# Four graph layers on one core: edge rows loaded by SyncE, ten of eighteen edge one-hots made by GpSimd

## The chip, the cores and the metric

The kernel runs on one core of a Trainium2 chip. Its engines are TensorE (PE, with its weight loads as PEld), VectorE (DVE), ScalarE (ACT), GpSimd (POOL) and SyncE (SP); each has its own instruction queue, and they meet only at semaphores. The metric is the device time in microseconds (us) of one execution, the median of several; less is better.

## The reference

Four graph layers follow each other, each with a residual and a layer norm, on 6250 nodes with 128 features and 106250 edges sorted by destination. Only the first layer is touched by the change. It sums the feature rows of a node's incoming edges, divides by their number, and sends the node's row and the mean through a small network:

```python
summed = segment_sum(edge_attr, col, num_segments=n)
cnt = segment_sum(ones(edges), col, num_segments=n)
agg = summed / maximum(cnt, 1.0)[:, None]
h = concatenate([x, agg], axis=1) @ W1 + b1
h = (h - mu) * rsqrt(var + 1e-05) * gamma + beta
h = where(h >= 0, h, prelu_a[0] * h)
return h @ W2 + b2        # then x = layernorm(x + that)
```

## The kernel before

The nodes are cut into NW = 49 windows (the change calls them blocks) of 128. The edges of a window are a stretch of K = 18 times 128 edges, beginning at `first_i[w]`; `ea[:, w % 2, k, :]` is the k-th 128 x 128 tile of their features, in two buffers. The sum over edges is a product: for each k VectorE makes a one-hot tile `oh[:, w % 2, k, :]`, which has a 1 where the edge's destination in the window (`dloc`) equals the column number (`iota_f`), and TensorE multiplies `ea` by it and adds the 18 products up in PSUM (`l0_features`, line 1698).

The first stage (about 225 to 880 us of the span) does three things at once, skewed by one window each. For window w it makes the edge sums and the dense count matrix between window w and all others (the adjacency, used by later stages); for window e = w - 1 it makes the hidden layer; for window f = w - 2 it makes the output and its norm. The counts go in 32 blocks: VectorE makes two kinds of bf16 one-hots for them in four batches each (`lo_onehots`, line 1145, and `comb_onehots`, line 1151; called lo0 to lo3 and comb0 to comb3 here), TensorE multiplies them (line 1718), and ScalarE copies each eight-bank set of four blocks out of PSUM (`count_blocks`, line 789, eight per window, q0 to q7).

The order of the work is written out by hand on each engine:
- TensorE: blocks 0 to 3; the hidden products of e (lines 1724 to 1726); blocks 4 to 7; the output of f (lines 1692 to 1694); blocks 8 to 15; features k = 0 to 10 of w; blocks 16 to 23; the turn of e's hidden rows (1684, 1685); blocks 24 to 31; features k = 11 to 17, after which `s_edge` counts; the turn of the x rows (1688).
- VectorE: lo0, comb0, the turned hidden rows of f (1140), lo1, comb1, the 18 one-hots of w in one instruction (line 1062), then the steps of f's end (1094, 1097, 1100, 1103, 1072, 1084, 1087) and of e's hidden norm (1123, 1126, 1129, 1132, 1075) between lo2, comb2, lo3 and comb3.
- ScalarE: three copies for the hidden products (802, 805, 806); q0; a copy of the product (815); the load of the edge rows of window w + 1 (`load_edges`: a wait on `s_edge`, a register load of `first_i`, line 772, and the DMA, line 773); q1 to q3; two roots (783, 779); q4, q5; four hidden halves (796, 797); the copy of x (826); q6, q7.
- GpSimd: one store of the finished rows per window (`store_z`, line 694). Before the stage it issues 98 gathers (line 675).
- SyncE: the store of the counts of w (`store_adjacency`, line 552), then a wait for its landing, which frees the count buffer.

`s_edge` starts at CREDIT = 2, so that a wait for w + 1 means that the features of window w - 2 are summed, whose buffers w will use.

Of the kernel before, what the change touches and what calls it, by code (L numbers as in the profile page):

```python
# [26 lines left out]
N, E, D = 6250, 106250, 128  # L27
P = 128
# [3 lines left out]
K = 18  # L32
# [10 lines left out]
TILES8 = [(a, min(a + 8, K)) for a in range(0, K, 8)]  # L43
NT = len(TILES8)
CREDIT = 2
L1_STEPS = 3


# [157 lines left out]
def build(nc, A, out):  # L206
    ctx = ExitStack()
    with ctx:
# [3 lines left out]
        def sem(name):  # L212
            return ctx.enter_context(nc.semaphore(name))
# [240 lines left out]

        s_zst = [sem(f"z_rows_stored{t}") for t in range(L1_STEPS)]; s_zg = [sem(f"z_rows_gathered{i}") for i in range(2)]
        s_kvst = [sem(f"kv_rows_stored{i}") for i in range(2)]
        s_oh16 = sem("sparse_onehot_ready")
        s_ap = [sem(f"piece_loaded{i}") for i in range(2)]; s_psum = sem("piece_summed"); s_pacc = sem("piece_accumulated")
        s_tl = [sem(f"tail_piece_loaded{i}") for i in range(TRING)]; s_tsum = sem("tail_summed"); s_tacc = sem("tail_accumulated")
# [37 lines left out]
        def at_window(t, w):  # L497
            return t[:, bass.ds(w.v, 1), :].rearrange("p a d -> p (a d)")
# [16 lines left out]
        def _(sp):  # L515
# [28 lines left out]
            windows(sp, 0, load_window)  # L544

            def usual_case():
                sp.wait_ge(s_dloc, 1)
                sp.dma_start(drow_tab.rearrange("w (p k) -> p w k", p=P), dloc16[:, :, :]).then_inc(s_drowst, 16)

                def store_adjacency(w, G):  # L550
                    sp.wait_ge(s_evac, (w.v + 1) * (WB // EV) + CREDIT)
                    sp.dma_start(adj[bass.ds(w.v, 1), :, :, :].rearrange("a p w n -> p (a w n)"),
                                 abuf[:, w.mod(2), :, :].rearrange("p w n -> p (w n)")).then_inc(s_ab, 16)
                    sp.wait_ge(s_ab, (w.v + 1) * 16)
                    sp.sem_inc(s_abf, 1)
                windows(sp, 0, store_adjacency)

                def store_kv(e):
                    sp.wait_ge(s_store, e + 1)
                    sp.dma_start(kv_tab[e * P:(e + 1) * P, :], store[:, e % 2, :]).then_inc(s_kvst[e % 2], 16)  # L560
                stored = 0
                sp.wait_ge(s_edge, NW + CREDIT)
                for d, (t, w) in enumerate(DENSE):
                    if d >= 3:
                        sp.wait_ge(s_fagg, summed(*DENSE[d - 3]))
                        if DENSE[d - 3][0] == L1_STEPS - 1:
                            while stored <= DENSE[d - 3][1] - 2:
                                store_kv(stored)
                                stored += 1
                    sp.dma_start(aslot[:, d % 3, :, :].rearrange("p w n -> p (w n)"),  # L570
                                 adj[w, :, :, :].rearrange("p w n -> p (w n)")).then_inc(s_a[d % 3], 16)

                def load_dst_row(w):
                    sp.wait_ge(s_ohT, w.v + 1)
                    sp.dma_start(drow[:, w.mod(2), :],
                                 drow_tab[bass.ds(w.v, 1), :].to_broadcast([P, CHUNK])).then_inc(s_drow[w.mod(2)], 16)

                def load_piece(c, g):
                    n = W(c.i, DG * c.rest + g, DG * c.unroll)
                    k = group_windows(g)  # L580
                    sp.wait_ge(s_psum, c.v * (DG + 1) + (g + 2 if g >= 2 else g + 1))
                    sp.dma_start(piece[:, n.mod(2), 0:k, :, :].rearrange("p w s n -> p w (s n)"),
                                 adj[CHUNK_W * g:CHUNK_W * g + k, :, bass.ds(c.v * CHUNK_W, CHUNK_W), :]
                                 .rearrange("w p s n -> p w (s n)")).then_inc(s_ap[n.mod(2)], 16)

                def load_attention(w, e, c, j, ahead):
                    if ahead == 2:
                        load_dst_row(w.plus(2))
                    if c is not None:
                        for g in PARTS_OF[j]:  # L590
                            if g < DG:
                                load_piece(c, g)
                sp.wait_ge(s_drowst, 16)
                load_dst_row(W(0, 0, 0))
                load_dst_row(W(0, 1, 0))
                for e in range(stored, NW):
                    store_kv(e)
                attention(sp, load_attention)
                for g in range(DG):
                    k = group_windows(g)  # L600
                    if g == 0:
                        sp.wait_ge(s_agg, NW - 1 + CREDIT)
                    if g == 3:
                        sp.wait_ge(s_agg, NW + CREDIT)
                    if g >= TRING:
                        sp.wait_ge(s_tsum, g - TRING + 1)
                    sp.dma_start(tpiece[g % TRING][:, 0:k, :, :].rearrange("p w s n -> p w (s n)"),
                                 adj[CHUNK_W * g:CHUNK_W * g + k, :, NW - TAIL:NW, :]
                                 .rearrange("w p s n -> p w (s n)")).then_inc(s_tl[g % TRING], 16)
                for g in range(DG):  # L610
                    k = group_windows(g)
                    sp.wait_ge(s_norm, min(CHUNK_W * (g + 1), NW))
                    if k == CHUNK_W:
                        sp.dma_start(out[CHUNK_W * g * P:CHUNK_W * (g + 1) * P, :].rearrange("(w p) d -> p w d", p=P),
                                     X[:, CHUNK_W * g:CHUNK_W * (g + 1), :]).then_inc(s_outst, 16)
                    else:
                        sp.dma_start(out[(NW - 1) * P:N, :], X[0:LAST, NW - 1, :]).then_inc(s_outst, 16)
                sp.wait_ge(s_outst, 16 * DG)
# [26 lines left out]
        def _(pool):  # L645
# [42 lines left out]
                windows(pool, phase, store_window)  # L688

            def usual_case():  # L690
                def store_z(w, G):
                    pool.wait_ge(s_z, w.v + 1)
                    pool.sem_inc(s_spare, 1)
                    pool.dma_start(z_tab[0][bass.ds(w.v * P, P), :], zp[0][:, bass.ds(w.v, 1), :].rearrange("p a d -> p (a d)")).then_inc(s_zst[0], 16)  # L694
                windows(pool, 0, store_z)
                for n, (t, w) in enumerate(GATHERED):
                    if w == SPARSE_OF[t][0]:
                        pool.wait_ge(s_zst[t], 16 * NW)
# [51 lines left out]
        def _(act):  # L750
# [16 lines left out]
            copy(l3_m[:, :], psA[:, 0:D]).then_inc(s_foldc, 1)  # L767
            copy(l3_v[:, :], psA[:, D:2 * D]).then_inc(s_foldc, 1)

            def load_edges(w):  # L770
                act.wait_ge(s_edge, w.v + 1)
                first = act.value_load(first_i[0:1, bass.ds(w.v, 1)], min_val=0, max_val=E - CHUNK)  # L772
                act.dma_start(ea[:, w.mod(2), :, :].rearrange("p k d -> p (k d)"),
                              A["edge_attr_128"][bass.ds(first, CHUNK), :].rearrange("(p k) d -> p (k d)", p=P)
                              ).then_inc(s_ea[w.mod(2)], 16)

            def hidden_std(n):
                act.wait_ge(s_var, n)
                nc.scalar.activation(std_h[:, :], mv_h[:, 1:2], ACT.Sqrt, bias=eps_t[:, :]).then_inc(s_std, 1)
# [19 lines left out]
            def l0(w, e, f, summed=True):  # L799
# [12 lines left out]
                for q in range(WB // EV):  # L812
                    if e is not None and q == 1:
                        act.wait_ge(s_mm, e.v + 1)
                        copy(hneg, psA[:, D2:2 * D2]).then_inc(s_xw, 1)
                    if w is not None and q == 1 and (w.unroll or w.rest < NW - 1):
                        load_edges(w.plus(1))
                    if f is not None and q == 4:
                        std_of(f.v * 2 + 2)
                    if e is not None and q == 4:  # L820
                        hidden_std(e.v * 2 + 1)
                    if e is not None and q == 6:
                        hidden_halves(e)
                    if w is not None:
                        if q == 6:
                            copy(xs[:, :], at_window(X, w)).then_inc(s_xs, 1)
                        count_blocks(w, q)
# [65 lines left out]
                std_of(VAR3 + w.v + 1)  # L893

            def usual_case():
                load_edges(W(0, 0, 0))
                skewed_twice(act, l0, lambda: copy_tables(1))
                for t in range(1, L1_STEPS):
                    for w in range(NW):
# [43 lines left out]
        def _(dve):  # L943
# [116 lines left out]

            def onehot(w, numbers):
                return V.tensor_tensor(
                    oh[:, w.mod(2), :, :], at_window(dloc, w).unsqueeze(2).to_broadcast([P, K, P]),
                    numbers.unsqueeze(1).to_broadcast([P, K, P]), ALU.is_equal)

            def onehot_l2(w):
                return V.tensor_tensor(
# [548 lines left out]
        def _(pe):  # L1616
# [78 lines left out]

            def l0_features(w, a, b):
                for k in range(a, b):
                    m = mm(acc[:, w.mod(2), 0:P], ea[:, w.mod(2), k, :], oh[:, w.mod(2), k, :], start=(k == 0), stop=(k == K - 1))  # L1698
                if b == K:
                    m.then_inc(s_edge, 1)  # L1700
# [319 lines left out]
```

## Time and profile before

| | |
|---|---|
| median of three runs | 2880.45 us (2879.47 to 2881.59) |
| the profiled execution | 2874.24 us, of which the span is 2872.5 us |
| busy, share of the span | PE 82%, PEld 65%, DVE 69%, ACT 36%, POOL 52% |
| granted TensorE clock, mean | 0.979 |
| first stage, 300 to 850 us | DVE 503.18, PE 431.20, ACT 377.66, POOL 23.22 us busy in 550 us |

The last line is the one that matters here. The shares of the whole span mix stages with other limits: GpSimd's 52% are nearly all gathers of the later stages, and in the first stage it does one store per window. The chain of waits of the stage says what the time is made of; busy shares alone don't. A "q" behind an engine's name (ACTq, SPq) marks its sequencer: register loads and DMA issues, which aren't counted as busy but take the engine's queue all the same.

### The profile page before, as it was taken

How to read it: one execution, taken by the hardware profiler on the slowest of the kernel's cores; microseconds unless marked ns; L12 is line 12 of the kernel's file. 1: busy time of each engine (PE TensorE's matmuls, PEld its weight loads, DVE VectorE, ACT ScalarE, POOL GpSimd, SP SyncE). 2: the span in 40 equal slices, each digit the busy share in tenths (PEclk: the TensorE clock that was granted, in tenths of full speed). 3: DMA queues.
4: the chain of work that ended last, by engine and by line, in shares of the span. 5: the costliest groups of instructions: out<-in, count | busy, mean ns of one | idle time of the engine just before them, and what ended most of it. 6: DMA issues, size and time to landing. Idle time of an engine off the chain costs nothing.

```text
span 2872.5 us, 50209 instructions
## 1 busy us (share of the span) xinstructions
PE 2348.0 (82%) x18212; PEld 1875.4 (65%) x18212; DVE 1984.7 (69%) x3882; ACT 1022.2 (36%) x1659; POOL 1506.5 (52%) x1546
## 2 busy tenths in 40 slices
PE   7786777777778999999999945778778777787887
PEld 6685666666667888888777735555555555555554
DVE  8897999999993443444555556777777777777775
ACT  0004666666661000000111134444444444444434
POOL 1282000000005774774777557777777777777740
PEclk9999999999999999999999967999999999999998
DMA  3015565565558998998777734666666666666663
GB/s 86 7 23 147 213 237 219 219 234 214 227 221 308 341 339 319 328 346 317 273 255 265 248 103 130 207 202 204 198 204 196 198 203 203 207 197 205 197 188 114
DMA packets 248463, 613.41 MB, mean 214 GB/s; under 512 B 66956, under 2 KB 176614, under 8 KB 220784
## 3 DMA queue, kind: packets, MB, share of 16 engines
q1 hardware_dynamic: 164160, 391.07, 39.5%
q0 software_dynamic: 62976, 155.91, 17.7%
q10 hardware_dynamic: 21168, 64.23, 6.3%
q8 instruction: 109, 1.79, 0.2%
q14 instruction: 50, 0.41, 0.0%
HBM read 512.91 MB, written 99.02 MB: 213 GB/s over the span
## 4 chain that ended last, share of the span: by engine, by line
PE 46%; ACT 20%; DVE 12%; issue 9%; POOL 6%; DMA 4%; ACTq 3%; DVEq 0%; SPq 0%; POOLq 0%
PE acc L1758 18%; PE pair L1812 7%; ACT r_l L845 6%; DVE sc L1308 4%; PE acc L1698 4%; ACT r_zq L789 4%; PE pair L1829 4%; POOL r_oh L702 4%; PE psA L1636 3%; ACT r_l L847 3%; POOL r_rows L713 3%; DVE r_rows L1306 2%; ACTq L772 2%; PE pair L1718 2%; PE pair L1848 1%
## 5 line engine op out<-in xcount | busy, mean ns | idle before, releaser
L713 POOL DMA_INDIRECT r_rows<-kv_tab,idx_cur x882 | 837.2, 949 | 302.0 <-issue 300.5
L1758 PE MATMUL acc<-r_zq,r_rows 128*128 128x256 f16 x5733 | 656.8, 273 | 8.2 <-DMA r_rows<-adj 4.4
L702 POOL DMA_INDIRECT r_oh<-z_tab,src_all x540 | 528.6, 979 | 226.0 <-issue 165.9
L1758 PEld LDWEIGHTS acc<-r_zq,r_rows 128*128 128x128 bf16 x5733 | 563.1, 98 | 88.8 <-issue 15.2
L1812 PE MATMUL pair<-r_zq,r_l 128*128 128x128 f32 x1764 | 237.5, 289 | 161.2 <-DVE r_rows L1306 90.9
L1829 PE MATMUL pair<-r_oh,r_w 128*128 128x512 bf16 (+1 forms) x1716 | 365.3, 368 | 0.0
L789 ACT CAST r_zq<-pair 128x784 bf16<-128x784 f32 x392 | 306.1, 837 | 163.5 <-PE pair L1718 162.9
L694 POOL DMA_DIRECT2D z_tab<-r_zq x49 | 26.5, 542 | 614.3 <-DVE r_zq L1087 614.3
L1812 PEld LDWEIGHTS pair<-r_zq,r_l 128*128 128x128 f32 x1764 | 214.8, 197 | 194.6 <-DVE r_rows L1306 111.1
L1886 PE MATMUL acc<-r_rows,r_oh 128*128 128x136 f32 x1764 | 226.4, 289 | 85.7 <-DVE r_rows L1320 85.7
L1886 PEld LDWEIGHTS acc<-r_rows,r_oh 128*128 128x128 f32 x1764 | 218.1, 198 | 106.8 <-issue 106.6
L1829 PEld LDWEIGHTS pair<-r_oh,r_w 128*128 128x128 bf16 x1716 | 163.9, 98 | 171.0 <-issue 2.2
L1718 PE MATMUL pair<-r_rows 128*128 128x196 bf16 x1568 | 188.9, 252 | 105.8 <-ACT r_zq L789 62.3
L1718 PEld LDWEIGHTS pair<-r_rows 128*128 128x128 bf16 x1568 | 129.1, 98 | 151.2 <-ACT r_zq L789 78.4
L1698 PE MATMUL acc<-r_oh,r_rows 128*128 128x128 f32 x1764 | 219.2, 279 | 9.0 <-DMA r_rows<-in_edge_attr 9.0
L833 ACT COPY xT<-psB 128x128 f32<-128x128 f32 x49 | 13.0, 266 | 600.0 <-PE psB L1789 600.0
L1237 DVE TENSOR_SCALAR yb<-acc,nin 128x128 f32<-128x128 f32 x98 | 34.4, 351 | 272.9 <-PE acc L1758 272.9
L845 ACT ACTIVATE r_l<-r_tab,minus_p 128x2304 f32<-128x2304 f16 x49 | 219.9, 4488 | 0.0
L1698 PEld LDWEIGHTS acc<-r_oh,r_rows 128*128 128x128 f32 x1764 | 208.8, 195 | 9.4 <-issue 9.3
L1306 DVE TENSOR_TENSOR r_rows<-r_rows,pair 128x512 f32<-128x512 f32 (+1 forms) x245 | 146.6, 630 | 69.9 <-PE pair L1812 41.1
L859 ACT ACTIVATE acc<-sc 128x144 f32<-128x144 f32 x49 | 14.4, 294 | 505.4 <-DVE sc L1311 505.4
L1151 DVE TENSOR_TENSOR r_rows<-r_tab 128x1568 bf16<-128x1568 bf16 x196 | 188.6, 962 | 0.0
(229 smaller groups left out, 3480.1 us busy)
## 6 DMA issues: line engine op xcount, KB each, us to landing
r_rows<-adj SPq DMA_DIRECT2D x117, 1568.0 KB
adj<-r_zq SPq DMA_DIRECT2D x49, 1568.0 KB, 5.4
r_oh<-adj SPq DMA_DIRECT2D x132, 512.0 KB, 4.3
r_rows<-in_edge_attr ACTq DMA_DIRECT2D x49, 1152.0 KB, 5.6
r_tab<-drow_tab SPq DMA_DIRECT2D x49, 576.0 KB, 4.3
r_rows<-kv_tab,idx_cur POOLq DMA_INDIRECT x882, 2.8
r_oh<-z_tab,src_all POOLq DMA_INDIRECT x540
r_rows<-adj SPq DMA_DIRECT2D x12, 640.0 KB, 4.5
```

The costliest lines, as they stand in the source:

```text
L702: pool.indirect_dma_start(zrows[:, n % 2, k, :], None, z_tab[t], bass.IndirectOffsetOnAxis(ap=src_all[:, w, k:k + 1], axis=0)).then_inc(s_ ...
L713: pool.indirect_dma_start(rows[:, w.mod(2), k * D2:(k + 1) * D2], None, kv_tab, bass.IndirectOffsetOnAxis(ap=idx_cur[:, w.mod(2), k:k + 1] ...
L789: copy(v, c.rearrange("p b (w n) -> p b w n", n=BN)).then_inc(s_evac, 1)
L845: nc.scalar.activation(ohT[:, :, :], drow[:, w.mod(2), :].rearrange("p (e k) -> p k e", k=K), ACT.Abs, bias=minus_p[:, :]).then_inc(s_dist, 1)
L1151: V.tensor_tensor(coh[:, q * QB // 2:(q + 1) * QB // 2, :, :], comb_t[:, bass.ds(at, QB)].rearrange("p (b t) -> p b t", t=2).unsqueeze(2). ...
L1306: V.tensor_tensor(kv[:, a:b, 0:D], kv[:, a:b, 0:D], qe, ALU.mult).then_inc(s_prod, 1)
L1698: m = mm(acc[:, w.mod(2), 0:P], ea[:, w.mod(2), k, :], oh[:, w.mod(2), k, :], start=(k == 0), stop=(k == K - 1))
L1718: m = mm(pair[(b // EV) % 2][:, b // 2 % 2, at:at + BW], loh[:, b // 2, :, b % 2], coh[:, b // 2, :, b % 2], start=True, stop=True)
L1758: m = mm(acc[:, G % 2, 0:D2], lhs, rhs, start=(s == 0), stop=(s == steps - 1))
L1812: m = mm(pair[0][:, (w.mod(2) + g) % 2, at:at + D], ohT[:, k, :], at_window(Q, w), start=True, stop=True)
L1829: m = mm(pair[1][:, g % 2, 0:k * P].rearrange("p (w n) -> p w n", n=P), part, piece[:, n.mod(2), 0:k, s, :], start=(s == 0 and i == 0), st ...
L1886: m = mm(acc[:, 0, 0:D + H], oh[:, 0, k, :], r, start=(k == 0), stop=(k == K - 1))
```

## The change

Three edits belong together. The load of the edge rows leaves ScalarE and goes to SyncE, where it stands between the store of the counts of w and the wait for that store's landing, and fetches window w + 2; the loads of windows 0 and 1 stand ahead of the store of `drow_tab`. The one-hots k = 8 to 17 are made by GpSimd with one `tensor_scalar` of 128 x 128 each; VectorE keeps k = 0 to 7 in one instruction. TensorE waits ahead of k = 8 for ten counts of a new semaphore per window. GpSimd's row store moves behind the ten one-hots, as its loop is written out.

```diff
+KD = 8
+        s_ohp = sem("l0_late_onehots_ready")
 # SyncE
+                def load_edges(v):
+                    first = sp.value_load(first_i[0:1, bass.ds(v.v, 1)], min_val=0, max_val=E - CHUNK)
+                    sp.dma_start(ea[:, v.mod(2), :, :]..., A["edge_attr_128"][bass.ds(first, CHUNK), :]...
+                                 ).then_inc(s_ea[v.mod(2)], 16)
+                sp.wait_ge(s_hmm, 2 * HSTEPS)
+                load_edges(W(0, 0, 0))
+                load_edges(W(0, 1, 0))
                 sp.wait_ge(s_dloc, 1)
                 sp.dma_start(drow_tab..., dloc16[:, :, :]).then_inc(s_drowst, 16)
...
                     sp.dma_start(adj[bass.ds(w.v, 1), :, :, :]..., abuf[:, w.mod(2), :, :]...).then_inc(s_ab, 16)
+                    if more:
+                        sp.wait_ge(s_edge, w.v + 1 + CREDIT)
+                        load_edges(w.plus(2))
                     sp.wait_ge(s_ab, (w.v + 1) * 16)
                     sp.sem_inc(s_abf, 1)
 # GpSimd
+                pool.wait_ge(s_dloc, 1)
+                pool.wait_ge(s_rep, 3)
+                for w in range(NW + 3):
+                    if w < NW:
+                        pool.wait_ge(s_edge, w + 1)
+                        for k in range(KD, K):
+                            nc.gpsimd.tensor_scalar(oh[:, w % 2, k, :], iota_f[:, :], dloc[:, w, k:k + 1], None, ALU.is_equal).then_inc(s_ohp, 1)
+                    if w >= 3:
+                        pool.wait_ge(s_z, w - 2)
+                        pool.dma_start(z_tab[0][(w - 3) * P:(w - 2) * P, :], zp[0][:, w - 3, :]).then_inc(s_zst[0], 16)
 # ScalarE
-                    if w is not None and q == 1 and (w.unroll or w.rest < NW - 1):
-                        load_edges(w.plus(1))
...
-                load_edges(W(0, 0, 0))
 # VectorE
-                    oh[:, w.mod(2), :, :], at_window(dloc, w).unsqueeze(2).to_broadcast([P, K, P]),
-                    numbers.unsqueeze(1).to_broadcast([P, K, P]), ALU.is_equal)
+                    oh[:, w.mod(2), 0:KD, :], at_window(dloc, w)[:, 0:KD].unsqueeze(2).to_broadcast([P, KD, P]),
+                    numbers.unsqueeze(1).to_broadcast([P, KD, P]), ALU.is_equal)
 # TensorE
                 for k in range(a, b):
+                    if k == KD:
+                        pe.wait_ge(s_ohp, (w.v + 1) * (K - KD))
                     m = mm(acc[:, w.mod(2), 0:P], ea[:, w.mod(2), k, :], oh[:, w.mod(2), k, :], start=(k == 0), stop=(k == K - 1))
```

## Rows read from the trace of the kernel before

**Rows 1.** Stretch of the stage: us, busy by engine (instructions), clock, DMA share, GB/s

```profile
300.00:850.00 550.00, 431.20 (x3499) 356.75 (x3498) 503.18 (x949) 377.66 (x820) 23.22 (x43) 1.00 0.59 224
```

**Rows 2.** Chain that ended last, 300 to 850 by line, one window's pieces: start, us, what

```profile
by line: ACT r_zq L789 20.0%; PE acc L1698 19.7%; issue 11.5%; ACTq L772 8.2%; PE pair L1718 7.0%; PE psA L1724 5.5%; PE psA L1726 5.0%; ACT r_l L796 4.6%; ACT r_l L797 3.6%; ACTq L773 3.3%; ACT xT L802 2.6%; ACT xs L826 2.0%; PE psA L1725 
...
513.41 0.87 ACTq L772
```

**Rows 3.** Timeline of VectorE, one window: start, us, engine, line, operation, [idle before <- releaser]

```profile
511.51 2.55 DVE L1062 TENSOR_TENSOR r_oh<-r_dst,iota_f 128x2304 f32<-128x2304 f32 x1
514.42 0.29 DVE L1094 TENSOR_TENSOR yb<-psB,X 128x128 f32<-128x128 f32 x1 [0.35 <-PE psB L1694]
...
515.55 0.67 DVE L1145 TENSOR_TENSOR r_rows<-r_tab 128x1024 bf16<-128x1024 bf16 x1
...
517.60 0.16 DVE L1103 RECIPROCAL rstd<-std 128x1 f32<-128x1 f32 x1 [0.36 <-ACT std L783]
...
519.75 0.97 DVE L1151 TENSOR_TENSOR r_rows<-r_tab 128x1568 bf16<-128x1568 bf16 x1
...
522.76 0.69 DVE L1145 TENSOR_TENSOR r_rows<-r_tab 128x1024 bf16<-128x1024 bf16 x1
...
524.25 2.55 DVE L1062 TENSOR_TENSOR r_oh<-r_dst,iota_f 128x2304 f32<-128x2304 f32 x1
```

**Rows 4.** Timeline of TensorE, the same window

```profile
511.76 0.70 PE L1724 MATMUL psA<-r_l,xT 128*128 128x256 f32 x2 [0.62 <-ACT r_st L806]
...
520.78 0.88 PE L1718 MATMUL pair<-r_rows 128*128 128x196 bf16 x8 [0.86 <-DVE r_rows L1151]
521.50 1.75 PE L1698 MATMUL acc<-r_oh,r_rows 128*128 128x128 f32 x14
523.08 0.27 PE L1688 MATMUL psB<-ident,xs 128*128 128x128 f32 x1
```

**Rows 5.** Timeline of ScalarE, the same window

```profile
515.13 2.24 ACT L789 CAST r_zq<-pair 128x784 bf16<-128x784 f32 x3 [1.42 <-PE pair L1718]
...
522.37 1.57 ACT L789 CAST r_zq<-pair 128x784 bf16<-128x784 f32 x2
523.78 0.33 ACT L802 COPY xT<-psB 128x128 f32<-128x128 f32 x1
...
524.10 0.35 ACT L806 COPY r_st<-acc 128x128 f32 x1
```

**Rows 6.** Line 1062, whole run: duration ns min/median/max, first and last start us

```profile
L1062 DVE TENSOR_TENSOR r_oh<-r_dst,iota_f x49: 2548/2551/2555, 225.2 to 855.9; 128x2304 f32<-128x2304 f32 x49
```

**Rows 7.** Timelines of GpSimd and VectorE, first 13 us

```profile
7.88 0.29 POOL L655 TENSOR_SCALAR_AFFINE_SELECT ident<-ident 128x128 f32<-128x128 f32 x1 [0.16 <-POOL empty L653]
...
9.03 1.52 POOL L668 IOTA r_tab<- 128x256 bf16 x1
10.52 2.23 POOL L669 IOTA r_tab<- 128x392 bf16 x1
...
8.97 3.87 DVE L953 CAST ident<-ident 128x128 bf16<-128x128 f32 x1 [7.50 <-POOL bbase L665]
```

**Rows 8.** Timeline at the stage's start, gathers of GpSimd beside VectorE

```profile
225.56 3.05 POOL L675 DMA_INDIRECT r_st<-edge_tab,row_i  x1 [0.30 <-issue]
...
228.32 0.97 DVE L1151 TENSOR_TENSOR r_rows<-r_tab 128x1568 bf16<-128x1568 bf16 x1
...
228.91 1.19 POOL L675 DMA_INDIRECT r_st<-edge_tab,row_i  x1 [0.30 <-issue]
...
238.56 0.93 POOL L675 DMA_INDIRECT r_st<-edge_tab,row_i  x1 [0.30 <-issue]
```

**Rows 9.** Timeline of TensorE there, its first features

```profile
239.04 4.09 PE L1698 MATMUL acc<-r_oh,r_rows 128*128 128x128 f32 x22 [8.97 <-DMA r_rows<-in_edge_attr]
```

**Rows 10.** DMA issues, whole run: KB each, median us from issue to landing

```profile
adj<-r_zq SPq DMA_DIRECT2D x49, 1568.0 KB, 5.4
...
r_rows<-in_edge_attr ACTq DMA_DIRECT2D x49, 1152.0 KB, 5.6
```

More of the change, by code:

```diff
@@ L546, in usual_case, with store_adjacency @@
             def usual_case():
+                def load_edges(v):
+                    first = sp.value_load(first_i[0:1, bass.ds(v.v, 1)], min_val=0, max_val=E - CHUNK)
+                    sp.dma_start(ea[:, v.mod(2), :, :].rearrange("p k d -> p (k d)"),
+                                 A["edge_attr_128"][bass.ds(first, CHUNK), :].rearrange("(p k) d -> p (k d)", p=P)
+                                 ).then_inc(s_ea[v.mod(2)], 16)
+                sp.wait_ge(s_hmm, 2 * HSTEPS)
+                load_edges(W(0, 0, 0))
+                load_edges(W(0, 1, 0))
                 sp.wait_ge(s_dloc, 1)
                 sp.dma_start(drow_tab.rearrange("w (p k) -> p w k", p=P), dloc16[:, :, :]).then_inc(s_drowst, 16)
-                def store_adjacency(w, G):
+                def store_adjacency(w, more=True):
                     sp.wait_ge(s_evac, (w.v + 1) * (WB // EV) + CREDIT)
@@ L553, in store_adjacency @@
                                  abuf[:, w.mod(2), :, :].rearrange("p w n -> p (w n)")).then_inc(s_ab, 16)
+                    if more:
+                        sp.wait_ge(s_edge, w.v + 1 + CREDIT)
+                        load_edges(w.plus(2))
                     sp.wait_ge(s_ab, (w.v + 1) * 16)
                     sp.sem_inc(s_abf, 1)
-                windows(sp, 0, store_adjacency)
+                with sp.Fori(0, (NW - 3) // 2) as i:
+                    for h in range(2):
+                        store_adjacency(W(i, h, 2))
+                store_adjacency(W(0, NW - 3, 0))
+                store_adjacency(W(0, NW - 2, 0), False)
+                store_adjacency(W(0, NW - 1, 0), False)
                 def store_kv(e):
@@ L690, in usual_case @@
             def usual_case():
[L691 to L695, printed above, removed]
+                pool.wait_ge(s_dloc, 1)
[8 more added lines that the diff above has]
+                        pool.dma_start(z_tab[0][(w - 3) * P:(w - 2) * P, :], zp[0][:, w - 3, :]).then_inc(s_zst[0], 16)
                 for n, (t, w) in enumerate(GATHERED):
@@ L768, in _ @@
             copy(l3_v[:, :], psA[:, D:2 * D]).then_inc(s_foldc, 1)
[L770 to L775, printed above, removed]
             def hidden_std(n):
```

## The prediction

> **What bounds the kernel now.** The edits touch the first stage only, so I read that stage and leave the shares of the whole span aside. First the busy times of 300 to 850 us [rows 1]: VectorE works 503.18 of 550 us, 91%, which makes it look like the limit. Then the chain of waits over the same stretch [rows 2]: VectorE is not among its large shares. It runs through TensorE's features, ScalarE's copies, and ScalarE's sequencer: 8.2% on the register load of line 772 and 3.3% on the DMA issue of line 773. So two things are nearly equally late, and only one window of the timeline tells them apart. Two starts of line 1062 lie 524.25 - 511.51 = 12.74 us apart [rows 3]: that is the period. The stage has 49 of them [rows 6]; from the third window on they are regular, which makes 46 x 12.74 us.
>
> Three rings can set a period. The reader can close each by following one engine until it waits.
> - VectorE alone: its two waits in the window are 0.35 and 0.36 us [rows 3], so it has 12.03 us of work in 12.74.
> - ScalarE and TensorE: ScalarE's q1 starts 1.42 us late [rows 5], since the edge load stands ahead of it, with a register load of 0.87 [rows 2], a wait and the issue. This ring is what the chain shows, 12.74 us. Without those 1.42 it is 11.3.
> - A mixed ring, which no single view names. From the start of line 1094 at 514.42 VectorE goes to the end of comb3 at 520.72 [rows 3], 6.30 us. TensorE then needs until 523.35 for blocks 24 to 31, the last features and the turn of x [rows 4], 2.63. ScalarE starts its copies 0.43 later, because q6 and q7 end only at 523.94 [rows 5]; free, it would start about 0.10 later. Copies to line 1724: 524.10 + 0.35 - 523.78 = 0.67, and 0.05 for the hop. From line 1724 at 511.76 [rows 4] to line 1094 at 514.42 [rows 3]: 2.66. Sum 6.30 + 2.63 + 0.43 + 0.72 + 2.66 = 12.74.
>
> **The change part by part.**
>
> **The edge load leaves ScalarE.** The ScalarE ring falls by 1.4 to 11.3 us. In the mixed ring the 0.36 us that line 1103 waits for the root [rows 3] go, as the root stands behind q1 to q3 on ScalarE; and 0.33 of the 0.43 ahead of the copies go, as q4 to q7 come earlier. The mixed ring becomes 5.94 + 2.63 + 0.10 + 0.72 + 2.66 = **12.05 us**, and it is now the latest. That is a gain of 0.69 per window, 46 x 0.69 = 32 us. On SyncE the load has a wait for `s_edge` of w ahead of it, and behind it stands the release of the count buffer, which waits for the store's landing anyway, 5.4 us after its issue [rows 10]. The features end in the same window's last 2 us, so the release isn't later. The rows for w + 2 are issued more than a period before TensorE wants them, and landed in 5.6 us so far [rows 10]: covered, even if they queue behind a 5.4 us store. Cost nothing; without that cover it would be the excess over about 14 us.
>
> **The one-hots leave VectorE.** The instruction takes 2.55 us for 18 x 128 columns [rows 6]; 8 x 128 columns at the same rate with the same start cost take about 1.22. VectorE's work falls by 1.33 to 10.7 us. But in the mixed ring line 1062 isn't contained: VectorE comes from comb3 to the end of line 1062 in 520.72 to 526.80, 6.08 us, and line 1094 may start 12.05 - 5.94 = 6.11 us after comb3. So this edit by itself buys a slack of 1.3 us in front of line 1094 and no time.
>
> **The one-hots on GpSimd.** No row shows GpSimd's `tensor_scalar`. The nearest is its affine select on the same 128 x 128 f32 tile, 0.29 us [rows 7]; I take 0.29, with nothing (an operation all beside VectorE's) and twice that, 0.58, as ends, because the select too reads and writes a whole tile but does not read a scalar per partition. Ten make 2.9 us of a 12 us period: TensorE's new wait at k = 8 is met a whole window early, since the work may begin when window w - 2 is summed. Behind the ten stands the row store, whose data come only with line 1087, about 5 us after line 1094, by when the ten are done. As far as the queues go, the cost is nothing.
>
> What it costs VectorE is the question. GpSimd's gathers show that it and VectorE get in each other's way: one that started 0.31 us into line 1062 (225.25 to 227.80) took 3.05 us, and ended 0.81 after that instruction; one beside line 1151 (to 229.29) took 1.19 and ended 0.81 after it; undisturbed it takes 0.93 [rows 8]. So GpSimd waits for the running VectorE instruction and gets in right behind it. The other direction has one row: a VectorE cast of a 128 x 128 tile that started at 8.97 ended at 12.84, just behind two GpSimd iotas that filled 9.03 to 12.75 [rows 7]. The Trainium skill (SBUF — State Buffer, "SBUF: two separate sides") speaks against this change: it calls the shared port pair an exclusive lock, held for a whole instruction, so that the later engine fully blocks. By that rule, the rows of the gathers and of the cast agree, and each GpSimd one-hot is a stop of VectorE unless VectorE is idle or in an instruction that needs no second port.
>
> I count it with turns taken, one instruction each, as rows 8 show for GpSimd. Times are from the end of comb3. The features end at 523.25 [rows 4], 2.53. lo1 runs to 2.73 [rows 3]; GpSimd's first goes in to 3.02, comb1 to 3.99, the second to 4.28, the eight one-hots to 5.50. From there to lo2, which starts 1.13 after line 1094 [rows 3], at 7.24, VectorE waits or works from PSUM or on one tile: six more go in free. The last two stop comb2 for 0.21 and lo3 for 0.12. The two early stops fall into the slack. Period 12.05 + 0.33 = **12.4 us**.
>
> **The start.** SyncE issues the first rows once the second histogram is summed, ahead of everything that now delays them, so I let the 8.97 us that TensorE waits for them [rows 9] go. But GpSimd is in its gathers until 239.49 [rows 8], then needs a branch and 2.9 us, so k = 8 comes at about 243.4 to 244.5 where the features ended at 243.13 [rows 9]. Between 2 us less (shorter gathers beside a shorter line 1062) and 2 more; I take 1 more.
>
> **Sum.** 46 x (12.74 - 12.4) = 15.6 less, 1 more: 14.6. The profiled execution took 2874.24, so it would take about 2860; the median of the runs is 2880.45, 6.2 above it, so the forecast is **2866 us**. Without any stop it is 2880.45 - 32 - 2 = 2846.
>
> **The rivals.**
> - **GpSimd keeps the port for all ten.** They stand in its queue with no wait between them, and the cast in rows 7 was passed over once between two iotas. Then comb1 starts at 2.73 + 2.9 = 5.63, the eight one-hots end 0.88 + 1.22 later at 7.73, and line 1094 is 7.73 - 6.11 = 1.62 late: period 13.67, 46 x 0.93 = 43 slower, 2923 us. It decides from 0.2 us of held port per operation (2.73 + 2.0 + 2.10 is 0.7 behind 6.11, all that the ScalarE edit gives). For it: the cast. Against: it is one row, of a cast behind iotas and not of a product of two tiles; and in rows 8 the turns alternate.
> - **The operation costs 0.58.** With turns taken, only three fit before lo2, and six stop lo2, comb2, lo3 and what follows by 0.4 to 0.5 each, some 2.9 us: period 14.95, 46 x 2.2, about 2980 us. Nothing in the rows speaks for a doubled price but the scalar read.
> - **Gain and stops cancel.** Alternating at 0.35 to 0.4 us, or ten in a row at 0.2: period 12.65 to 12.85, 2875 to 2886 us.
> - **The change doesn't do what it says**: the rows land late on SyncE, or TensorE waits at k = 8. That needs 14 us of landing or more than 1.2 us per one-hot; I give it no chance of its own.
>
> **How the numbers follow.** A measurement of this kernel can tell about 0.2%, 5.8 us, from no change. Turns taken at 0.29 or less, 2846 to 2874: 0.48, and below that 0.02. Cancelled: 0.13. GpSimd keeps the port, 2887 to 2925: 0.28. Doubled price: 0.09. So faster 0.50, same 0.13, slower 0.37. The forecast alone would have 2846 to 2874; as cases of both signs hold much, the range is 2846 to 2925 and leaves out 0.11.
>
> **What would show it.** Right: q1 right behind line 815; no wait ahead of line 1103; line 1062 near 1.22 us; VectorE waiting about 0.6 us ahead of line 1094 for line 1694; GpSimd's one-hots in the stretch between the last features and lo2, most of them near 0.3 us apart; period 12.4. Wrong: comb1 or line 1062 that starts only behind the tenth one-hot, or lo2 and comb2 with longer times than before; a wait of TensorE on GpSimd ahead of line 1698; any wait on the edge rows. If VectorE's instructions aren't lengthened at all, the period should be 12.05.

## The result, and the profile after

| | median | lowest to highest |
|---|---|---|
| before | 2880.84 us | 2879.47 to 2881.59 |
| after | 2836.56 us | 2835.70 to 2840.84 |

The changed kernel takes 0.985 of the time before, 95% interval 0.9833 to 0.9867: 44.3 us less. The forecast was 14.6 us less, and its range ended at 2846 us. So the direction was right and the size was not: the gain is three times the forecast.

Most of it lies in the first stage. The first product of the next stage starts at 838.5 us instead of 881.0, 42.5 us earlier. In the line's rows below (duration min/median/max, first and last start), the first is of the kernel before, the second of the one after. Lines of the kernel after lie 14 to 17 further down: 1076 is the old 1062, 1108 the old 1094, 1117 the old 1103, 1159 and 1165 the old 1145 and 1151, 1714 the old 1698, 806 the old 789. The stages behind, which the change leaves alone, took 1991.5 us in the profiled execution of the kernel before and 2000.7 in that of the kernel after, so these two executions as a whole lie only 33.4 us apart; in the profiled executions of the runs below they take 1992 to 2000. The first stage is therefore measured by its end.

```profile
L1758 PE MATMUL acc<-r_zq,r_rows x5733: 272/273/417, 881.0 to 1655.9; 128*128 128x256 f16 x198
```

```profile
L1774 PE MATMUL acc<-r_zq,r_rows x5733: 269/273/421, 838.5 to 1623.5; 128*128 128x256 f16 x198
```

Busy times of the stretch from 300 to 800 us, as in [rows 1]; VectorE fell from 91% to 87% and GpSimd rose from 4% to 86%. Below it the chain of waits of the same stretch by line, as in [rows 2].

```profile
300.00:800.00 500.00, 415.79 (x3417) 350.00 (x3415) 435.69 (x933) 381.69 (x802) 428.78 (x466) 1.00 0.65 241
```

```profile
by line: issue 18.9%; PE acc L1714 13.3%; DVE r_rows L1165 11.0%; PE pair L1734 10.3%; PE psA L1740 5.9%; PE psA L1742 5.3%; DVE stats_h L1140 3.5%; ACT r_st L823 2.5%; DVE r_zq L1098 2.4%; PE psB L1706 2.1%; PE psB L1707 1.9%; PE psA L1741
```

ScalarE's register load and DMA issue are gone from the chain, and VectorE's comb one-hots (line 1165), which had no large share, hold 11.0%. That is the mixed ring of the prediction. The timeline of VectorE over one window answers to [rows 3]:

```profile
507.76 1.21 DVE L1076 TENSOR_TENSOR r_oh<-r_dst,iota_f 128x1024 f32<-128x1024 f32 x1
510.35 0.29 DVE L1108 TENSOR_TENSOR yb<-psB,X 128x128 f32<-128x128 f32 x1 [1.38 <-PE psB L1708]
...
511.48 0.68 DVE L1159 TENSOR_TENSOR r_rows<-r_tab 128x1024 bf16<-128x1024 bf16 x1
...
512.23 0.99 DVE L1165 TENSOR_TENSOR r_rows<-r_tab 128x1568 bf16<-128x1568 bf16 x1
513.13 0.15 DVE L1117 RECIPROCAL rstd<-std 128x1 f32<-128x1 f32 x1
513.21 0.78 DVE L1159 TENSOR_TENSOR r_rows<-r_tab 128x1024 bf16<-128x1024 bf16 x1
...
515.24 0.97 DVE L1165 TENSOR_TENSOR r_rows<-r_tab 128x1568 bf16<-128x1568 bf16 x1
516.12 0.78 DVE L1159 TENSOR_TENSOR r_rows<-r_tab 128x1024 bf16<-128x1024 bf16 x1
...
519.59 1.21 DVE L1076 TENSOR_TENSOR r_oh<-r_dst,iota_f 128x1024 f32<-128x1024 f32 x1
```

The period is 519.59 - 507.76 = 11.83 us instead of 12.74, and 46 x 0.91 = 41.9 us. The 18 one-hots that took 2.55 us are eight that take 1.21, and VectorE waits 1.38 us behind them: it has time to spare there. The wait ahead of line 1117 is gone. Two of the four lo batches take 0.78 us instead of 0.68, and comb2 (line 1165 at 512.23) takes 0.99 instead of 0.94; no other instruction of this window is longer by more than 0.02. On ScalarE q1 (line 806) now starts where the copy ahead of it ends, without the 1.42 us of [rows 5]:

```profile
509.26 0.37 ACT L832 COPY r_l<-psA 128x256 f32<-128x256 f32 x1 [0.91 <-PE psA L1742]
509.62 0.81 ACT L806 CAST r_zq<-pair 128x784 bf16<-128x784 f32 x1
```

GpSimd's one-hots one by one, in the same window:

```profile
506.99 2.36 POOL L716 TENSOR_SCALAR r_oh<-iota_f,r_dst 128x128 f32<-128x128 f32 x1 [1.70 <-PE acc L1714]
509.35 0.60 POOL L716 TENSOR_SCALAR r_oh<-iota_f,r_dst 128x128 f32<-128x128 f32 x1
...
511.67 0.95 POOL L716 TENSOR_SCALAR r_oh<-iota_f,r_dst 128x128 f32<-128x128 f32 x1
512.60 1.08 POOL L716 TENSOR_SCALAR r_oh<-iota_f,r_dst 128x128 f32<-128x128 f32 x1
513.66 0.80 POOL L716 TENSOR_SCALAR r_oh<-iota_f,r_dst 128x128 f32<-128x128 f32 x1
...
515.19 1.40 POOL L716 TENSOR_SCALAR r_oh<-iota_f,r_dst 128x128 f32<-128x128 f32 x1
516.54 0.59 POOL L719 DMA_DIRECT2D z_tab<-r_zq  x1
```

The first lasts through two VectorE instructions, line 1165 (506.87 to 507.83) and line 1076 (507.76 to 508.97), and ends 0.38 after them. The next four, beside VectorE's idle time and its steps on PSUM and on one tile, take 0.59 or 0.60. Of the last five, four end 0.38 to 0.47 after a lo or comb batch of VectorE that ran beside them (the one of 513.66 at 514.46, line 1159 at 513.99). So it is mostly GpSimd that pays: the ten take 9.6 us, not the 2.9 of the prediction. The ten still end inside the window, and the chain does not run through them.

The start of the stage, TensorE and then GpSimd, answers to [rows 8] and [rows 9]:

```profile
229.19 2.05 PE L1714 MATMUL acc<-r_oh,r_rows 128*128 128x128 f32 x16
242.81 1.65 PE L1714 MATMUL acc<-r_oh,r_rows 128*128 128x128 f32 x6 [11.57 <-POOL r_oh L716]
```

```profile
235.97 0.93 POOL L694 DMA_INDIRECT r_st<-edge_tab,row_i  x1 [0.30 <-issue]
236.93 11.60 POOL L716 TENSOR_SCALAR r_oh<-iota_f,r_dst 128x128 f32<-128x128 f32 x20
```

The 8.97 us that TensorE waited for the first edge rows are gone, but it waits 11.57 us for GpSimd, whose gathers end at 236.9 and whose first ten one-hots take 5.8 us more.

### The profile page after: what moved, and what is told of

It reads as the page before. It is cut to its first block, busy times and chain, and to the rows that moved or that the text cites. A ratio compares the mean times of both kernels' runs of the same rounds, so it can differ in the third digit from the quotient of the medians.

```text
span 2839.2 us, 50537 instructions
## 1 busy us (share of the span) xinstructions
PE 2347.9 (83%) x18212; PEld 1880.7 (66%) x18212; DVE 1918.1 (68%) x3882; ACT 1034.4 (36%) x1658; POOL 1961.1 (69%) x2036
## 4 chain that ended last, share of the span: by engine, by line
PE 39%; DVE 17%; POOL 15%; ACT 13%; issue 11%; DMA 4%; DVEq 1%; ACTq 0%; POOLq 0%; SPq 0%
PE acc L1774 11%; POOL r_oh L726 9%; PE pair L1828 7%; ACT r_l L860 6%; DVE sc L1322 4%; PE pair L1845 4%; POOL r_st L694 3%; PE acc L1714 3%; ACT r_l L862 3%; POOL r_rows L737 3%; DVE r_rows L1165 2%; PE pair L1734 2%; DVE r_rows L1320 2%; PE psA L1650 2%; PE pair L1864 1%
## 5 line engine op out<-in xcount | busy, mean ns | idle before, releaser
L716 POOL TENSOR_SCALAR r_oh<-iota_f,r_dst 128x128 f32<-128x128 f32 x490 | 458.7, 950 | 90.5 <-PE acc L1714 90.5
L1734 PE MATMUL pair<-r_rows 128*128 128x196 bf16 x1568 | 180.8, 252 | 58.0 <-DVE r_rows L1165 53.6
L874 ACT ACTIVATE acc<-sc 128x144 f32<-128x144 f32 x49 | 14.4, 294 | 506.3 <-DVE sc L1325 506.3
```

What stands on the lines that cost most here:

```text
L716: nc.gpsimd.tensor_scalar(oh[:, w % 2, k, :], iota_f[:, :], dloc[:, w, k:k + 1], None, ALU.is_equal).then_inc(s_ohp, 1)
L1734: m = mm(pair[(b // EV) % 2][:, b // 2 % 2, at:at + BW], loh[:, b // 2, :, b % 2], coh[:, b // 2, :, b % 2], start=True, stop=True)
```

## The experiments

What was open: how much each edit brings, why the mixed ring is shorter than its sum, what GpSimd really costs VectorE, and what the start is worth. The medians are of four runs, of ten for the one-hots alone; the ratio is to the kernel before, timed beside them. The period is that of one window, where windows differ by more than 0.1 us their mean from the fourth on.

| run | median | ratio, 95% interval | period |
|---|---|---|---|
| the change | 2836.56 | 0.985 [0.9833, 0.9867] | 11.83 |
| load move alone | 2819.40 | 0.9785 [0.9769, 0.9802] | 11.68 |
| one-hots alone | 2881.03 | 0.9996 [0.9986, 1.0005] | 12.74 |
| six on GpSimd | 2832.69 | 0.9833 [0.9817, 0.985] | 11.84 |
| fourteen on GpSimd | 2899.45 | 1.0062 [1.0045, 1.0079] | 13.03, mean |
| third batch early | 2812.40 | 0.9768 [0.9752, 0.9784] | 11.30 |
| load move alone, third batch early | 2843.77 | 0.9875 [0.9858, 0.9891] | 12.18, mean |
| zeros written instead | 2827.94 | one run | 11.68 |
| first windows on VectorE | 2824.56 | 0.9812 [0.9795, 0.9828] | 11.83 |
| both, ten on GpSimd | 2803.72 | 0.9732 [0.9716, 0.9749] | 11.30 |
| both, eight on GpSimd | 2801.21 | 0.972 [0.9703, 0.9736] | 11.30 |
| both, six on GpSimd | 2805.06 | 0.9732 [0.9716, 0.9748] | 11.30 |

**The load move alone.** With KD = 18 VectorE makes all one-hots, GpSimd none, and TensorE has no wait ahead of them.

```diff
-KD = 8
+KD = 18
```

> Only the edge rows move to SyncE; VectorE makes all 18 one-hots. Ring theory (the period is set by the mixed ring through line 1094, comb3, the last features, ScalarE's copies and the hidden products; the one-hots aren't in it): the period falls from 12.74 to about 12.05, where VectorE's 12.03 us of work is just behind, so about 2848 us (2844 to 2856). Rival, VectorE's work sets the period: nothing changes on VectorE, so 12.7 and 2875 to 2881 us.

It is faster than the whole change by 17 us and below both forecasts. VectorE's timeline of one window, with all 18 one-hots:

```profile
506.00 2.55 DVE L1076 TENSOR_TENSOR r_oh<-r_dst,iota_f 128x2304 f32<-128x2304 f32 x1
508.70 0.29 DVE L1108 TENSOR_TENSOR yb<-psB,X 128x128 f32<-128x128 f32 x1
...
510.42 0.17 DVE L1114 BATCH_NORM_AGGREGATE mv<-stats 128x2 f32<-128x6 f32 x1
510.51 0.15 DVE L1143 BATCH_NORM_AGGREGATE mv_h<-stats_h 128x2 f32<-128x6 f32 x1
510.57 0.94 DVE L1165 TENSOR_TENSOR r_rows<-r_tab 128x1568 bf16<-128x1568 bf16 x1
511.43 0.15 DVE L1117 RECIPROCAL rstd<-std 128x1 f32<-128x1 f32 x1
511.50 0.67 DVE L1159 TENSOR_TENSOR r_rows<-r_tab 128x1024 bf16<-128x1024 bf16 x1
...
513.42 0.97 DVE L1165 TENSOR_TENSOR r_rows<-r_tab 128x1568 bf16<-128x1568 bf16 x1
...
517.68 2.55 DVE L1076 TENSOR_TENSOR r_oh<-r_dst,iota_f 128x2304 f32<-128x2304 f32 x1
```

The period is 11.68 us with VectorE doing all its old work, so neither the 12.05 of the mixed ring nor the 12.03 of VectorE alone was a bound. The chain of waits has the shares of the whole change (comb one-hots 11.1%, features 13.6%): the mixed ring binds here too, only a shorter one. From line 1108 to the end of comb3 (line 1165 at 513.42) it is 513.42 + 0.97 - 508.70 = 5.69 us, where the prediction had 5.94. Before, the same stretch had this row behind the root of [rows 3]:

```profile
517.80 0.69 DVE L1145 TENSOR_TENSOR r_rows<-r_tab 128x1024 bf16<-128x1024 bf16 x1
```

From the root's start to that lo3 it was 517.80 - 517.60 = 0.20 us; without a wait it is 511.50 - 511.43 = 0.07. From line 1094 (now 1108) to the root it was 517.60 - 514.42 = 3.18 and is 511.43 - 508.70 = 2.73. The wait of 0.36 us, once gone, gives back 0.45 + 0.13, and 0.03 further on: neighbours that don't wait start before the one ahead has ended. TensorE's first features run without a wait:

```profile
229.41 4.10 PE L1714 MATMUL acc<-r_oh,r_rows 128*128 128x128 f32 x22
```

**The one-hots alone.**

The GpSimd, VectorE and TensorE parts of the change go into the kernel before, and the load of the edge rows stays on ScalarE, behind q0, as these lines of it have it:

```python
                    if w is not None and q == 1 and (w.unroll or w.rest < NW - 1):
                        load_edges(w.plus(1))
```

> Only the ten one-hots move to GpSimd; the edge load stays on ScalarE. Ring theory: the ring of ScalarE and TensorE with the edge load in it stays at 12.6 to 12.7, so 2874 to 2881 us. Rival, VectorE's work sets the period: 1.33 us less per window, period 11.4 to 11.8, 2820 to 2840 us.

No change in ten runs. ScalarE's timeline has the DMA issue and the 1.42 us ahead of q1 (line 796 here) as before:

```profile
505.06 2.24 ACT L796 CAST r_zq<-pair 128x784 bf16<-128x784 f32 x3 [1.44 <-PE pair L1727]
...
517.33 0.36 ACTq L780 DMA_DIRECT2D r_rows<-in_edge_attr  x1
517.80 0.81 ACT L796 CAST r_zq<-pair 128x784 bf16<-128x784 f32 x1 [1.42 <-PE pair L1727]
```

VectorE gets 1.3 us lighter and waits 1.69 us for line 1701 instead. So a busy share of 91% was not the limit.

**Six and fourteen on GpSimd.**

```diff
-KD = 8
+KD = 12
```

> As the changed kernel, but GpSimd makes 6 one-hots and VectorE 12. Ring theory: VectorE has 0.53 us more work, out of the 1.38 us that it waits ahead of the output add, so the period stays at 11.83 and the time within 4 us of the changed kernel (2836). Rival, GpSimd's queue sets the period (9.6 us of one-hots, 0.59 of store, waits): four operations of 0.96 us less shorten it, so a shorter period and 2830 us or less. Second rival, the stops of VectorE by GpSimd cost time: four fewer of them, a period shorter by 0.1 to 0.4, 2820 to 2832 us.

```diff
-KD = 8
+KD = 4
```

> As the changed kernel, but GpSimd makes 14 one-hots and VectorE 4. If a one-hot takes GpSimd 0.96 us beside VectorE, as ten in 9.6 us say, 14 take 13.4, with the store and the hop about 14.2 to 14.5 us: GpSimd becomes the bound, TensorE waits on it, and the time is 46 x 2.5 = 115 us longer than the changed kernel, about 2950 us (2920 to 2965). Rival, the 0.96 us is only waiting that stretches to fill the time there is: the operation is 0.3 to 0.6 us, 14 fit into 11.83, and the time stays at 2836 us.

With six the period is that of ten, 11.84, and the time 4 us less, as the theory of the rings has it; both rivals asked for a shorter period. The 4 us lie at the start, where TensorE waits 5.39 us for GpSimd instead of 11.57. Lo3 and comb2 are as long as with ten (0.78 and 0.98 us), so the ring loses the same 0.15. With fourteen GpSimd is the bound: its one-hots are 95.6% of the chain of waits, and its timeline shows no idle time:

```profile
510.00 0.59 POOL L719 DMA_DIRECT2D z_tab<-r_zq  x1
510.64 12.78 POOL L716 TENSOR_SCALAR r_oh<-iota_f,r_dst 128x128 f32<-128x128 f32 x14
523.37 0.59 POOL L719 DMA_DIRECT2D z_tab<-r_zq  x1
```

12.78 + 0.59 us is the whole period of 13.36 here; from window to window it is 12.0 to 15.0, 13.03 in the mean. TensorE waits for it ahead of k = 4, 1.80 us in this window. The direction was as expected, the size not: 0.91 us for each instead of 0.96, and 2899 us instead of 2920 and more. Here, and not with ten, the price of a one-hot becomes a loss, and it does so through GpSimd's queue, not through stops of VectorE as in the "doubled price" of the prediction.

**Zeros written instead of one-hots.**

```diff
-  nc.gpsimd.tensor_scalar(oh[:, w % 2, k, :], iota_f[:, :], dloc[:, w, k:k + 1], None, ALU.is_equal).then_inc(s_ohp, 1)
+  nc.gpsimd.memset(oh[:, w % 2, k, :], 0.0).then_inc(s_ohp, 1)
```

> As the changed kernel, but GpSimd's ten operations are fills of the same ten tiles with zeros, which read nothing (the edge sums lack ten of their 18 tiles). Port theory: the 0.95 us of a one-hot beside VectorE is waiting for the read side of the port that VectorE's two-input instructions hold, and 0.58 is its own price; a fill reads nothing, so 0.15 to 0.25 us each, ten within 2.5 us, no longer instructions on VectorE, period 11.65 to 11.7, and TensorE's first wait about 4 us shorter: 2822 to 2829 us. Rival, any GpSimd operation is stretched beside VectorE: 0.5 us or more each.

Groups by line from 300 to 780 us (count | busy us, mean ns | idle before):

```profile
L1159 DVE TENSOR_TENSOR r_rows<-r_tab 128x1024 bf16<-128x1024 bf16 x165 | 112.1, 680 | 0.0
...
L716 POOL MEMSET r_oh<- 128x128 f32 x410 | 61.8, 196 | 107.9 <-PE acc L1714 107.9
```

As expected: a write of the same tile takes 0.196 us, the batches keep their 680 ns, and the period is the 11.68 us of the load move alone. In the changed kernel the same group, from 300 to 800 us, has a mean of 728:

```profile
L1159 DVE TENSOR_TENSOR r_rows<-r_tab 128x1024 bf16<-128x1024 bf16 x169 | 123.0, 728 | 0.0
```

So the 0.15 us that a window lost lie in the one-hots' reading or in their length; writing `oh` from GpSimd costs none of it. The run changes both at once and can't tell them apart. The Trainium skill (SBUF — State Buffer, "Who interferes with whom") says that a VectorE instruction with two SBUF inputs contends with a GpSimd instruction that reads SBUF and not with one that only writes it; by that rule these two groups come out as they do.

**The first two windows on VectorE.** VectorE makes all 18 one-hots of windows 0 and 1, GpSimd begins with window 2.

```diff
-                for w in range(NW + 3):
+                for w in range(2, NW + 3):
...
+                n = K if not w.unroll and w.rest < 2 else KD
...
+                pe.sem_inc(s_ohp, 2 * (K - KD))
```

> As the changed kernel, but VectorE makes all 18 one-hots of windows 0 and 1, and GpSimd begins with window 2. If the 11.57 us that TensorE waits for GpSimd's first one-hots are on the path, about 10 us less: 2824 to 2829 us. If the second half of the block tables, whose gathers end at 237 us, sets the start anyway, 0 to 3 us less: 2833 to 2837 us.

As expected: 12 us less than the changed kernel, at the same period. TensorE's first features start at 229.65 us and don't wait:

```profile
229.65 3.63 PE L1715 MATMUL acc<-r_oh,r_rows 128*128 128x128 f32 x22
```

**The third batch early, with and without the one-hot move.** In the ring that now binds, lo2 and comb2 stand between line 1108 and comb3, while VectorE waits 1.38 us ahead of line 1108. They are moved into that wait.

```diff
                     onehot(w, iota_f[:, :]).then_inc(s_oh0, 1)
+                batch(lo_onehots, 2)
+                batch(comb_onehots, 2)
                 step(ends)
                 step(hid)
                 step(ends)
                 step(hid)
-                batch(lo_onehots, 2)
                 step(ends)
                 step(hid)
-                batch(comb_onehots, 2)
                 step(ends)
```

> As the changed kernel, but VectorE makes lo2 and comb2 right behind the one-hots, ahead of the output add that it waits 1.38 us for, and no longer between the steps of the norms. Ring theory: the mixed ring loses 0.6 + 0.88 us and falls from 11.83 to about 10.4; the ring of ScalarE and TensorE (11.3 by the rows of before) is then the latest, period about 11.2 (10.9 to 11.4), 46 x 0.6 = 28 less, about 2808 us (2800 to 2818). Rival, GpSimd's queue: ten one-hots, the store and the hop are 10.9 us, and denser work of VectorE stretches the one-hots; then TensorE waits on GpSimd and the period stays at 11.6 to 12, 2828 to 2842 us.

> As the kernel with the load move alone (11.68 us period, 2819 us), with lo2 and comb2 ahead of the output add. Ring theory: the mixed ring goes down, but VectorE has about 11.55 us of work with all 18 one-hots, so only the 0.14 us that it waits is left to gain: period about 11.55, 2812 to 2816 us. Rival, VectorE's work isn't the next bound: period 11.2 as without the ten one-hots, about 2797 us.

With the one-hots on GpSimd the period falls to 11.30 us and the time by 24 us, as expected: the slack can be spent. Without them it rises to 12.0 us in most windows. The chain of waits by line, of the load move with the early batch, shows why: VectorE's one-hots of line 1076 hold 14.4%, and when the batch stood late they were not among the shares listed.

```profile
by line: issue 20.8%; DVE r_rows L1165 16.7%; DVE r_oh L1076 14.4%; DVE r_rows L1159 7.3%; PE acc L1714 6.5%; PE pair L1734 5.2%; ACT std L800 2.6%; DVE r_zq L1098 2.4%; DVE r_l L1089 1.7%; PE psA L1740 1.6%; DVEq L1159 1.6%; DVEq L96 1.6%;
```

That was not expected: the load move alone had VectorE at work for 11.54 us (11.68 less the wait ahead of line 1108, 5.8 us in 41 windows), and the same instructions in another order take 12.0. Its timeline shows the small steps that had batches between them now one behind the other:

```profile
508.84 0.17 DVE L1114 BATCH_NORM_AGGREGATE mv<-stats 128x2 f32<-128x6 f32 x1
509.07 0.18 DVE L1143 BATCH_NORM_AGGREGATE mv_h<-stats_h 128x2 f32<-128x6 f32 x1
509.37 0.16 DVE L1117 RECIPROCAL rstd<-std 128x1 f32<-128x1 f32 x1
509.58 0.69 DVE L1159 TENSOR_TENSOR r_rows<-r_tab 128x1024 bf16<-128x1024 bf16 x1
```

From the first of the three steps to the batch it is 509.58 - 508.84 = 0.74 us. With the batch late, where comb2 stands between the second and the third, the same three steps hold VectorE for 510.57 - 510.42 = 0.15 and 511.50 - 511.43 = 0.07, together 0.22. The difference of 0.52 us is the 0.47 lost, with 0.05 won elsewhere in the window.

That is not all of the 24 us. The busy times of the stretch from 300 to 780 us end with a granted TensorE clock of 0.96, where the load move alone has 1.00:

```profile
300.00:780.00 480.00, 404.40 (x3195) 342.88 (x3193) 458.66 (x873) 357.41 (x746) 20.99 (x39) 0.96 0.63 235
```

Twelve times in the stage the clock falls for about 3.4 us to 0.50, the 1.2 GHz level, while TensorE sums the last features (from 390.9 to 394.3 us, for one: their 14 products take 3.24 us instead of 1.75). After each of these falls one window is longer than 12.0, six of them about 12.45 and six 12.84 us, as VectorE then waits for TensorE ahead of line 1108 and for ScalarE's root ahead of line 1117. In these twelve windows the falls cost 7.5 us; the order costs 12.02 - 11.68 = 0.34 in each of 45 windows, 15.3. The work of TensorE ahead of a fall looks like that of the windows without one, so why the clock fell stays open.

**Both, with ten, eight and six on GpSimd.** The early batch and the start on VectorE together, KD = 8, 10 and 12.

> Ten one-hots on GpSimd, eight on VectorE as in the changed kernel; the third batch of look-up one-hots ahead of the step on the ends (as in the run with that batch early), and VectorE making all 18 one-hots of windows 0 and 1. The period should be the 11.30 us of the run with the early batch, in which GpSimd had no idle time left; only the start is shorter, by the 10 to 12 us that TensorE waited for GpSimd there. Theory (the start and the period are separate terms): 2812 - 11 = 2801 us, between 2797 and 2806. Rival (GpSimd begins two windows later, so nothing is gained, as it is the bound from then on and catches nothing up): 2808 to 2814 us.

> As the run before it, but eight one-hots on GpSimd and ten on VectorE. Eight take GpSimd about 8 x 1.07 + 0.59 = 9.2 us, so it has 2 us to spare; VectorE's work is that of the load move with the early batch, 12.01, less 8/18 of the one-hot instruction's 2.4 us, 10.9, and some 0.2 of lengthening. Theory (GpSimd was the bound at ten with the early batch): the period falls from 11.30 to 11.1 to 11.25, ScalarE's and TensorE's ring being next, and the time to 2792 to 2800 us. Rival (VectorE or the ring through ScalarE was already the bound at 11.30): no less than the run before it, 2800 to 2808 us.

> As the run before it, but six one-hots on GpSimd and twelve on VectorE. GpSimd has 4 us to spare; VectorE's work is 12.01 less 6/18 of 2.4 us, 11.2, and some 0.15 of lengthening: 11.35. Theory (at six VectorE is the bound, at ten GpSimd): period 11.3 to 11.4, 2800 to 2808 us, above the run with eight. Rival (the rings through ScalarE and TensorE bound all three): the three runs lie within 3 us of each other.

The first was as expected. The second was not: its theory, that GpSimd was the bound at ten, fell. With ten GpSimd was busy 478.26 of 480 us, with six 350.93, and the period is 11.30 in all three. The third lies in its forecast, but not for the reason given there, VectorE as the bound. The two stretches from 300 to 780 us, ten and then six (GpSimd's is the fifth busy time):

```profile
300.00:780.00 480.00, 412.99 (x3446) 352.71 (x3445) 450.85 (x937) 375.01 (x809) 478.26 (x468) 1.00 0.68 252
```

```profile
300.00:780.00 480.00, 412.81 (x3444) 352.42 (x3443) 460.19 (x938) 375.18 (x809) 350.93 (x300) 1.00 0.68 253
```

The chain by line of the run with eight names what binds all three, features, blocks, hidden products and ScalarE's copies, with no share of VectorE among the large ones (the chains with ten and with six have the same shares within 0.2%):

```profile
by line: PE acc L1715 22.2%; issue 13.5%; PE pair L1735 13.5%; ACT r_zq L806 13.0%; PE psA L1741 6.1%; PE psA L1743 5.5%; ACT r_l L814 5.5%; ACT r_l L813 5.4%; ACT r_st L823 3.1%; ACT xs L841 2.3%; PE psB L1707 2.1%; PE psB L1708 2.0%; PE p
```

That is the ring of ScalarE and TensorE, for which the prediction had 11.3 us. The three medians lie within 4 us and their intervals overlap; all three beat the change by 31 to 35 us, and the load move alone by 14 to 18. No difference between the three is shown.

## Why the prediction was right or wrong

**Which ring binds: right.** The edge load on ScalarE set the period. Taking it away moves the bound to the mixed ring, as the chain after shows; taking the one-hots away without it changes nothing (0.9996). The one-hot move buys slack and no time.

**The mixed ring at 12.05 us: the first step that failed.** It measured 11.68. Its 5.94 us on VectorE were 5.69, because the wait ahead of line 1103 was priced at the 0.36 us that its row shows and gave back 0.61. The next terms, 2.63 + 0.10 + 0.72 = 3.45, were 11.68 - 5.69 - 2.66 = 3.33, with the 2.66 and the 2.63 as predicted: ScalarE's copies start 0.04 us after the turn of x, and they and the hop take 0.66. That is 46 x 0.37 = 17 us of the 30 that were missed. The step also had no bounds: the range's low end of 2846 stood on the same sum, with only the stops taken out. That VectorE alone had 12.03 us of work fell with it, since the same instructions ran in 11.68. [rows 1] had said so ahead of any run: 503.18 of 550 us are 11.66 of 12.74, as the window has shorter gaps beside the two waits that were subtracted.

**What GpSimd costs VectorE: failed in size and in direction.** The one-hot was priced at 0.29 us with an end at 0.58; it takes 0.59 undisturbed and 0.95 in the mean of the 490, above both ends. And VectorE does not stop for it: it was to lose 0.33 us per window and lost 11.83 - 11.68 = 0.15. Of its longer instructions two stand in the ring, lo3 with 0.78 us instead of 0.67 and comb2 with 0.99 instead of 0.94; the other lo batch of 0.78 stands behind comb3 and costs nothing. In predicted terms that is 46 x 0.18 = 8 us. The second error is one of reading: [rows 8] showed GpSimd waiting for VectorE, and the prediction took the turns to be mutual on the strength of one cast in [rows 7]. The rule of the Trainium skill (SBUF — State Buffer, "SBUF: two separate sides") that the later engine fully blocks is seen here on GpSimd's side, in the one-hot of 2.36 us; on VectorE's side nothing longer than 0.10 us shows in this window.

**The two rivals on GpSimd: wrong.** "Keeps the port for all ten" asked for a line 1076 that starts behind the tenth one-hot; it starts behind the first one's start and ends before that one does. "The operation costs 0.58" had the price, but not the loss of 100 us that was to follow, as the price falls on a queue that has a whole window for it. The fourth rival asked for more than 1.2 us per one-hot before TensorE waits; with ten it took 0.95, and only fourteen filled the window.

**The start: right in the sum, wrong in both terms.** One microsecond more was forecast. The first and the last start of line 1062 lie 855.9 - 225.2 = 630.7 us apart [rows 6], those of line 1076

```profile
L1076 DVE TENSOR_TENSOR r_oh<-r_dst,iota_f x49: 1208/1212/1216, 225.3 to 815.4; 128x1024 f32<-128x1024 f32 x49
```

590.1, which is 40.6 less where the period alone gives 41.9: the start is about 1 us longer. The end of the stage, from there to the next stage's first product, is 25.1 and 23.1 us, 2.0 less, a term that the forecast does not have; with it the 42.5 come out. The sum is luck: GpSimd's gathers ended 2.6 us sooner than taken, and the ten one-hots took 5.8 us instead of 2.9. And what was booked as a wash is a loss of a gain: with the first two windows on VectorE the time is 12 us shorter.

**SyncE: right.** The landings, in us from issue, got longer, from 5.4 and 5.6 in [rows 10], and nothing waits for them:

```profile
adj<-r_zq SPq DMA_DIRECT2D x49, 1568.0 KB, 6.1
...
r_rows<-in_edge_attr SPq DMA_DIRECT2D x49, 1152.0 KB, 7.7
```

**The sum.** The stage's period was 0.57 us shorter than forecast, 46 x 0.57 = 26.2 us, and start and end together 1.6; 1.9 of the 29.7 us are not assigned, less than the runs of one kernel scatter. As parts, the load move brings 62.7 us less than the 2882.06 of the kernel before beside it, and the one-hots give 17 back: 10 to 12 at the start, and 46 x 0.15 = 6.9 in the windows.

Left open is why VectorE gives way by 0.05 to 0.10 us, and only in some instructions.

## What to carry to other kernels

- A wait that a timeline shows is not the whole price of the wait: instructions that follow each other without one overlap, here by 0.07 us and more. Give a ring that was worked out from a waiting timeline bounds of its own, below above all.
- An edit that makes slack and no time is worth something only if the order is changed to use it: here ten one-hots on GpSimd cost 17 us as they stood; with two batches moved into the wait that they left on VectorE the time falls by 24, to 5 to 7 less than the load move alone, whose interval it overlaps.
- Work moved to an engine with a queue of its own needs a price for the first round too, where that engine is still busy with something else.

## What of the hardware was not expected

- GpSimd's compare of a 128 x 128 f32 tile with one scalar per partition takes 0.59 us alone, twice its affine select of that size (0.29, [rows 7]) and three times its write of zeros (0.196).
- Beside VectorE's instructions on two tiles it takes 0.80 to 2.36 us in the window shown and ends 0.38 to 0.47 us after one of them has ended, while these are lengthened by 0.10 us at most.
- GpSimd at 478 of 480 us busy was not the bound: with six one-hots instead of ten it was busy 351 us, and the period stayed. Part of its busy time is waiting for VectorE: the same ten one-hots take 9.6 us where VectorE is busy 87% of the stretch, and 10.7 with the third batch early, where it is 94%.
